# Query products of the first attention: two of 128 rows, or three of 64 rows

## The chip, the cores and the metric

The kernel runs on one core of a Trainium2 chip. The metric is the device time of one execution in microseconds, the median of several runs; before the change it is 1278.06 us (three runs, 1278.04 to 1278.32). Engines are named as in the profile: PE is TensorE with PEld its weight loads, ACT is ScalarE, DVE is VectorE, POOL is GpSimd, SP is the engine that issues DMAs.

## The reference, cut to what matters

Four stages work on x of shape (32, 64, 256): an attention over a context, a mixture of experts, a second attention, a second mixture. The change concerns the first attention, with 8 heads of 64 rows. A batch element is a matrix of 64 rows (the model dimension) by 256 columns (the positions), for x as for the context.

```python
x = x + _L0_xattn_ref(_layernorm(x, axis=-1), ctx_2048, W_q, W_kv, W_out, b_out)
# inside, with xs and cs the transposed x and context:
q = xs @ W_q
k, v = jnp.split(cs @ W_kv, 2, axis=-1)
attn = softmax(einsum('bhqd,bhkd->bhqk', q * 64 ** -0.5, k))
out = einsum('bhqk,bhkd->bhqd', attn, v)
out = out @ W_out + b_out
```

## The kernel before, in words

The weights of queries and keys are multiplied once per head, so that a head's scores are (A^T x)^T c with A a 64 by 64 matrix: `score_w` holds A for four pairs of heads, 128 columns (two heads) by 64 rows, the 64 rows twice, on partitions 0 to 63 and 64 to 127. Products that need the precision of fp32 are made in fp32r from parts: a value is its fp32r rounding (high) plus the rest (low), `score_w[:, pair, 0]` and `[:, pair, 1]`, `ctx_split[..., 0/1]` and `q_split[..., 0/1]`. Three of the four partial products are kept: high high, low high, high low.

A tile is two batch elements b = 0, 1, one on each half of the partitions. There are 16 tiles of 8 steps, a step g is one pair of heads of one b (b = j % 2). The loop body is two tiles (16 steps, `Turns`); the first body, the last body and a tail are unrolled. All order of work is written out by hand: each engine runs its own list and waits on counting semaphores.

What one step does for step number g, by engine:

- GpSimd: `centre_rows`, `scale_rows` make the normalised rows `xn` of a later tile (L338, L345); `part_rows` splits them into `x_split` (L352 high, L356 low); `part_context` splits the context (L328, L331); `normalise` (L364) multiplies the exponentials of a step by the reciprocal sums.
- TensorE, in this order: `score(g)` (L431), twelve products of 64 rows, alternately on the two halves of the partitions; inside it, ahead of the last pair, the waits of `probs_to_turn(g - 4)` for the normalised probabilities and for both copies of the transposes before; `turn_probs(g - 4)` (L448), 16 transposes; in step 7 of a tile `turn_context` (L416) of the next tile; `project(g + 3)` (L406), the query products into `ps_q[:, 0]`, which wait for `x_parted` and for `q_ready` of the product before; `values(g - 5)` (L462). In step 5 of a tile the product comes behind `values` and `output` (L477), the output of the tile before.
- ScalarE: `copy_context` (L514, step 0), `keep_q_high(g + 2)` (L520), `exponents(g - 1)` (L527), `copy_turned` (L536), `copy_heads` (L542, odd steps).
- VectorE: `update` (L601, x gets the output; it waits for the high part of the next query product), `part_q(g + 2)` (L568, the low part), `maxima` (L575), `denominators` (L594, waits for the exponentials), `copy_turned` (L582), `copy_heads` (L588, even steps).

`x_split[:, k, b]` holds, for one b, the high part of its 64 rows on b's own half and the low part of the same rows on the other half. As `score_w` has the same 64 rows on both halves, one product of 128 rows sums high and low of x against the high (then the low) part of the weights: two products per step, with all four partial products.

TensorE's shape is printed with each group as rows*columns of the array: 64*128 for scores and transposes, 128*128 for the query products and for the context's transposes, 128*64 for values and output.

The loop's steps are counted here within a tile as step 0 to 7.

Of the kernel before, what the change touches and what calls it, by code (L numbers as in the profile page):

```python
# [9 lines left out]
ALU = mybir.AluOpType  # L10
# [3 lines left out]
P = 128  # L14
NB = 32
S = 64
D = 256
# [38 lines left out]
def wait(eng, sem, value):  # L56

    if isinstance(value, int) and value <= 0:
        return
    eng.wait_ge(sem, value)  # L60


class Turns:
# [7 lines left out]
    def exists(self, i, j):  # L71
        return not isinstance(i, int) or 0 <= self.body * i + j < self.steps
# [28 lines left out]
E0 = 64  # L101
# [130 lines left out]
UNITS = H0 // 2 * 2  # L232
BODY0 = 2 * UNITS
# [4 lines left out]
def tile_rows(x_all, t):  # L238
    return x_all[:, t, :] if isinstance(t, int) else x_all[:, bass.ds(t, 1), :].rearrange("p a n -> p (a n)")
# [10 lines left out]
def first_attention(nc, ctx_in, ctx_tile, ctx_twice, ctx_loaded, x_all, stats, mean_var, rstd, ident, score_w, out_w, bias0, room, prefetch, zero_picked):  # L250
    with ExitStack() as ctx:
        s = Scope(nc, ctx)
        ctx_split = s.sb("ctx_split", [P, 2, 2, 2, D], F32R)
        one = s.sb("one", [P, 1])
        ctx_T = s.sb("ctx_T", [P, 2, 2, P])
        xn = s.sb("xn", [P, 2, D])

        x_split = s.sb("x_split", [P, 2, 2, D], F32R)
# [13 lines left out]
        ps_q = s.ps("ps_q", [P, 2, D])  # L272
# [7 lines left out]
        x_high = s.sem("x_high")  # L280
        x_parted = s.sem("x_parted")
# [9 lines left out]
        probs_ready = s.sem("probs_ready")  # L291
# [10 lines left out]
        exists = turn.exists  # L302

        def tile_of(i, j):
            return 2 * i + j // UNITS

        with nc.Block() as block:

            @block.sync
            def _(sp):  # L310
                prefetch(sp)
                for n in range(2):
                    zero_picked(sp, n)
                with sp.Fori(1, TILES // 2) as i:
                    for k in range(2):

                        sp.wait_ge(scores_done, UNITS * (2 * i + k - 1))
                        load_context(sp, ctx_in, 2 * i + k, k, ctx_tile, ctx_twice, ctx_loaded)
                        zero_picked(sp, 2 * i + k)

            @block.gpsimd
            def _(pool):
                def part_context(i, j, b):

                    t, k = tile_of(i, j), j // UNITS % 2
                    pool.wait_ge(ctx_loaded[k], 48 * (i + j // BODY0 + 1))
                    wait(pool, scores_done, UNITS * (t - 1))
                    nc.gpsimd.tensor_tensor(ctx_split[:, k, b, 0, :], ctx_twice[:, k, b, :], one[:].to_broadcast([P, D]),  # L328
                                            ALU.mult).then_inc(ctx_high, 1)
                    pool.wait_ge(ctx_high, 2 * t + b + 1)  # L330
                    nc.gpsimd.tensor_tensor(ctx_split[:, k, b, 1, :], ctx_twice[:, k, b, :], ctx_split[:, k, b, 0, :],  # L331
                                            ALU.subtract).then_inc(ctx_parted, 1)

                def centre_rows(i, j):
                    t = tile_of(i, j)
                    wait(pool, x_parted, 2 * (t - 1))
                    mean = mean_var[:, t, 0:1] if isinstance(t, int) else mean_var[:, bass.ds(t, 1), 0:1].rearrange("p a o -> p (a o)")
                    nc.gpsimd.tensor_tensor(xn[:, j // UNITS % 2, :], tile_rows(x_all, t), mean.to_broadcast([P, D]),  # L338
                                            ALU.subtract).then_inc(centred, 1)

                def scale_rows(i, j):
                    t = tile_of(i, j)
                    own = xn[:, j // UNITS % 2, :]
                    pool.wait_ge(centred, t + 1)
                    nc.gpsimd.tensor_tensor(own, own, column(rstd, t).to_broadcast([P, D]), ALU.mult).then_inc(xn_ready, 1)  # L345

                def part_rows(i, j, b):
                    t, k = tile_of(i, j), j // UNITS % 2
                    own, other = slice(b * S, (b + 1) * S), slice((1 - b) * S, (2 - b) * S)
                    pool.wait_ge(xn_ready, t + 1)  # L350
                    wait(pool, q_done, UNITS * (t - 1))
                    nc.gpsimd.tensor_tensor(x_split[own, k, b, :], xn[own, k, :], one[own].to_broadcast([S, D]),  # L352
                                            ALU.mult).then_inc(x_high, 1)
                    pool.wait_ge(x_high, 2 * t + b + 1)

                    nc.gpsimd.tensor_tensor(x_split[other, k, b, :], xn[own, k, :], x_split[own, k, b, :],  # L356
                                            ALU.subtract).then_inc(x_parted, 1)
                    pool.wait_ge(x_parted, 2 * t + b + 1)

                def normalise(i, j):  # L360

                    pool.wait_ge(rden_ready, BODY0 * i + j + 1)
                    p3 = probs[:, j % 4]
                    nc.gpsimd.tensor_tensor(p3, p3, rden[:, j % 4, :].unsqueeze(2).to_broadcast([P, 4, D]),  # L364
                                            ALU.mult).then_inc(probs_ready, 1)

                def step(i, j):
                    if exists(i, j):
                        normalise(i, j)
                    b = j % UNITS - CTX_AT  # L370
                    if b in (0, 1) and exists(i, j - b + UNITS - CTX_AT):
                        part_context(i, j - b + UNITS - CTX_AT, b)
                    if j % UNITS == 6 and exists(i, j + UNITS + 2):
                        centre_rows(i, j + UNITS + 2)
                    if j % UNITS == 7 and exists(i, j + UNITS + 1):
                        scale_rows(i, j + UNITS + 1)
                    for b in range(2):
                        if j % UNITS == 2 + b and exists(i, j + UNITS - 2 - b):
                            pool.wait_ge(probs_ready, BODY0 * i + j + 1)
                            part_rows(i, j + UNITS - 2 - b, b)  # L380

                nc.gpsimd.memset(one[:], 1.0).then_inc(one_made, 1)
                pool.wait_ge(one_made, 1)
                for t in range(2):
                    centre_rows(0, UNITS * t)
                    scale_rows(0, UNITS * t)
                for b in range(2):
                    part_context(0, 0, b)
                pool.wait_ge(ctx_parted, 2)
                for b in range(2):  # L390
                    part_rows(0, 0, b)
                turn.run(pool, step)

            @block.tensor
            def _(pe):
                def project(i, j):

                    t, g, k, b = tile_of(i, j), BODY0 * i + j, j // UNITS % 2, j % 2
                    pe.wait_ge(x_parted, 2 * t + b + 1)
                    wait(pe, q_ready, g)  # L400
                    if (j - 4) % UNITS == 7:
                        wait(pe, ctxT_ready, turn.at_most(tile_of(i, j - 4) + 2, TILES))
                    if (j - 10) % UNITS == UNITS - 1:
                        wait(pe, x_updated, tile_of(i, j - 10) + 1)
                    for part in range(2):
                        last = nc.tensor.matmul(ps_q[:, 0, :], score_w[:, j // 2 % 4, part, :], x_split[:, k, b, :],  # L406
                                                start=(part == 0), stop=(part == 1))
                    last.then_inc(q_done, 1)

                def turn_context(i, j):  # L410
# [71 lines left out]
                def step(i, j):  # L482
                    if exists(i, j):
                        score(i, j)
                    elif exists(i, j - 4):
                        probs_to_turn(i, j - 4)
                    if exists(i, j - 4):
                        turn_probs(i, j - 4)
                    if j % UNITS == 7 and exists(i, j + UNITS):
                        turn_context(i, j + UNITS)  # L490
                    out_now = (j - 6) % UNITS == UNITS - 1 and exists(i, j - 6)
                    if exists(i, j + 3) and not out_now:
                        project(i, j + 3)
                    if exists(i, j - 5):
                        values(i, j - 5)
                    if out_now:
                        output(i, j - 6)
                        if exists(i, j + 3):
                            project(i, j + 3)

                turn_context(0, 0)
                for j in range(3):
                    project(0, j)
# [162 lines left out]
def column(a, t):  # L666
    return a[:, t:t + 1] if isinstance(t, int) else a[:, bass.ds(t, 1)]
# [1839 lines left out]
```

## Time and profile before

| | |
|---|---|
| median of three runs | 1278.06 us |
| profiled execution | 1278.64 us, span 1276.8 us |
| TensorE busy over the span | 1164.9 us (91%), 9974 products |
| TensorE weight loads busy | 973.6 us (76%) |
| VectorE, ScalarE, GpSimd busy | 889.2, 828.1, 755.1 us |
| mean granted TensorE clock | 0.96 |
| the query products L406 | 256, 65.4 us busy, 338 ns mean |
| the first attention | from about 27 us to about 450 us |

The profiled execution takes 1.8 us more than its span, for what lies around it. A timeline merges neighbouring instructions of one group: its start is that of the first, its length reaches to the end of the last. Ends of matmuls are modelled, starts are measured. In square brackets stands the idle time of the engine before the group and what ended it.

### The profile page before, as it was taken

To read this page: it belongs to the slowest core of one execution; us is meant where nothing else is said; L and a number is where in the kernel's file an instruction comes from. 1 tells how busy PE (TensorE), PEld (TensorE's weight loads), DVE (VectorE), ACT (ScalarE), POOL (GpSimd) and SP (SyncE) were. 2 spreads that over 40 slices of the span, in tenths; PEclk is the share of its full clock that TensorE was granted. 3 is DMA by queue.
4 is the path that set the end of the run, shared out by engine and by line. 5 is a ranking of instruction groups with operands and counts; after the bars stand their busy time and mean duration, and the time that the engine had idled before them with its cause. 6 is when DMAs were issued, how large, how long until landed. Compare 5 with 4: busy or idle time off the path is not lost. (4 is left out here: it accounts for less than half of the span.)

```text
span 1276.8 us, 32051 instructions
## 1 busy us (share of the span) xinstructions
PE 1164.9 (91%) x9974; PEld 973.6 (76%) x9974; DVE 889.2 (70%) x1998; ACT 828.1 (65%) x2794; POOL 755.1 (59%) x674
## 2 busy tenths in 40 slices
PE   2999999999999979998679999999999999849993
PEld 1677777777777678777568999899898999849893
DVE  3777778777778654347577778778787778745554
ACT  0888889888888743343466766666666666615552
POOL 2788888888888533005166667576767667441036
PEclk9999999999999959999799999999999999969997
DMA  7941221122111061112000000000000001403356
GB/s 224 306 125 52 78 70 49 49 74 74 49 49 51 2 227 68 58 54 69 8 5 5 10 5 22 6 22 4 21 4 21 8 13 57 114 29 109 109 160 193
DMA packets 76179, 84.66 MB, mean 66 GB/s; under 512 B 7126, under 2 KB 71613, under 8 KB 75830
## 3 DMA queue, kind: packets, MB, share of 16 engines
q1 hardware_dynamic: 71478, 70.98, 17.6%
q0 software_dynamic: 4608, 12.52, 3.2%
q8 instruction: 49, 0.80, 0.3%
q14 instruction: 44, 0.36, 0.1%
HBM read 46.06 MB, written 37.49 MB: 65 GB/s over the span
## 5 line engine op out<-in xcount | busy, mean ns | idle before, releaser
L364 POOL TENSOR_TENSOR probs<-probs,rden 128x1024 f32<-128x1024 f32 x128 | 242.4, 1894 | 67.1 <-DVE rden L594 60.4
L527 ACT ACTIVATE probs<-ps_s,neg_max 128x256 f32<-128x256 f32 x512 | 240.9, 514 | 0.4 <-DVE neg_max L575 0.3
L1722 PE MATMUL a_ps_p<-second_parts,a_rowsT_high 128*128 128x512 f32 x512 | 174.9, 423 | 3.6 <-DVE a_sin L1963 2.2
L1658 POOL TENSOR_TENSOR a_cos<-a_cos,a_sin 128x512 f32<-128x512 f32 x96 | 125.9, 1312 | 69.4 <-DVE a_sin L1963 68.5
L1872 ACT ACTIVATE a_probs<-a_ps_s,a_neg_max 128x128 f32<-128x128 f32 x256 | 90.7, 366 | 107.9 <-DVE a_neg_max L1970 107.9
L575 DVE TENSOR_REDUCE neg_max<-ps_s 128x4 f32<-128x1024 f32 x128 | 155.7, 1216 | 4.4 <-PE ps_s L431 4.3
L431 PEld LDWEIGHTS ps_s<-ctx_split,q_split 64*128 64x128 f32 x1536 | 105.5, 189 | 50.1 <-issue 45.6
L462 PE MATMUL ps_o<-o_w,ctx_T 128*64 128x256 f32 x1024 | 138.8, 392 | 0.6 <-ACT heads L542 0.6
L431 PE MATMUL ps_s<-ctx_split,q_split 64*128 64x256 f32 x1536 | 134.7, 305 | 2.6 <-ACT probs L527 2.6
L527 ACT ACTIVATION_READ_ACCUMULATOR probs<-ps_s,neg_max 128x1 f32 x512 | 125.4, 245 | 0.0
L1668 POOL TENSOR_TENSOR a_probs<-a_probs,a_rden 128x512 f32<-128x512 f32 x64 | 66.7, 1043 | 94.9 <-DVE a_rden L1976 94.7
L1661 POOL TENSOR_TENSOR a_cos<-a_cos,a_inv_rms 128x512 f32<-128x512 f32 x96 | 101.6, 1058 | 7.5
L1722 PEld LDWEIGHTS a_ps_p<-second_parts,a_rowsT_high 128*128 128x128 f32 x512 | 89.6, 193 | 17.3 <-issue 3.0
L1722 PE MATMUL a_ps_p<-second_parts,a_rowsT_low 128*128 128x512 f32 x256 | 101.8, 398 | 0.0
L462 PEld LDWEIGHTS ps_o<-o_w,ctx_T 128*64 128x64 f32 x1024 | 62.3, 136 | 35.0 <-ACT o_w L536 1.0
L568 DVE TENSOR_TENSOR q_split<-ps_q,q_split 128x256 fp32r<-128x256 f32 x128 | 53.6, 419 | 48.9 <-ACT q_split L520 48.8
L582 DVE COPY o_w<-ps_pT 128x512 f32<-128x512 f32 x128 | 86.0, 672 | 1.7 <-PE ps_pT L448 1.7
L448 PE MATMUL ps_pT<-ident,probs 64*128 64x64 f32 x2048 | 85.3, 222 | 1.5 <-DVE o_w L582 1.5
L536 ACT COPY o_w<-ps_pT 128x512 f32<-128x512 f32 x128 | 81.6, 637 | 3.4 <-PE ps_pT L448 3.4
L448 PEld LDWEIGHTS ps_pT<-ident,probs 64*128 64x128 f32 x2048 | 79.9, 138 | 3.1 <-issue 2.7
L406 PE MATMUL ps_q<-x_split,score_w 128*128 128x256 f32 x256 | 65.4, 338 | 13.9 <-POOL x_split L356 6.7
L1953 DVE TENSOR_REDUCE a_mean_sq<-a_square 128x4 f32<-128x512 f32 x96 | 65.4, 682 | 17.6 <-ACT a_square L1843 17.0
(325 smaller groups left out, 3128.6 us busy)
## 6 DMA issues: line engine op xcount, KB each, us to landing
picked_rows<-zero SPq DMA_DIRECT2D x16, 1152.0 KB, 5.0
a_rows<-picked_rows SPq DMA_DIRECT2D x46, 128.0 KB, 2.0
picked_rows<-e_y SPq DMA_DIRECT2D x46, 128.0 KB, 1.7
w<-L_ffn_W SPq DMA_DIRECT2D x4, 1408.0 KB, 11.6
ctx_twice<-ctx SPq DMA_DIRECT2D x32, 128.0 KB, 2.7
x_all<-x SPq DMA_DIRECT2D x4, 512.0 KB, 5.7
ctx_tile<-ctx SPq DMA_DIRECT2D x16, 128.0 KB, 2.1
w<-L_ffn_W SPq DMA_DIRECT2D x2, 1024.0 KB, 15.8
```

Source lines behind the costliest of these rows:

```text
L364: nc.gpsimd.tensor_tensor(p3, p3, rden[:, j % 4, :].unsqueeze(2).to_broadcast([P, 4, D]), ALU.mult).then_inc(probs_ready, 1)
L431: last = nc.tensor.matmul(ps_s[:, j % 2, 2 * r + qb, :], q_split[own, j % 4, qp, qb * P:(qb + 1) * P], ctx_split[own, k, b, cp, :], start= ...
L448: last = nc.tensor.transpose(ps_pT[:, half, 4 * r + 2 * kb + qb, :], probs[own, j % 4, 2 * r + qb, kb * P:(kb + 1) * P], ident[own, own])
L462: last = nc.tensor.matmul(ps_o[r * E0:(r + 1) * E0, :], ctx_T[:, k, kb, b * E0:(b + 1) * E0], probs_T[:, j % 2, r, kb, :], start=(kb == 0) ...
L527: last = nc.scalar.activation(probs[:, j % 4, c, :], ps_s[:, j % 2, c, :], ACT.Exp, bias=neg_max[:, j % 4, c:c + 1], scale=1.0, accum_out= ...
L536: nc.scalar.copy(halves_T[:, j % 2, 0], ps_pT[:, 0]).then_inc(turned_a, 1)
L575: nc.vector.tensor_reduce(neg_max[:, j % 4, :], ps_s[:, j % 2], AX.X, ALU.max, negate=True).then_inc(max_ready, 1)
L582: nc.vector.tensor_copy(halves_T[:, j % 2, 1], ps_pT[:, 1]).then_inc(turned_d, 1)
L1658: nc.gpsimd.tensor_tensor(turned_cos[:, n], turned_cos[:, n], turned_sin[:, n], ALU.add).then_inc(summed_up, 1)
L1661: nc.gpsimd.tensor_tensor(turned_cos[:, n], turned_cos[:, n], inv_rms[:, 2 * (j % 2) + n, :].unsqueeze(2).to_broadcast([P, HG, DH]), ALU.m ...
L1722: last = nc.tensor.matmul(ps_p[n][:], rowsT[r][:, k, source, c, :], weights[w][:, c, :], start=(m == 0), stop=(m == 5))
L1872: last = nc.scalar.activation(probs[:, m, a, :], ps_s[:, a, :], ACT.Exp, bias=neg_max[:, m, a:a + 1], scale=1.0, accum_out=den[:, m, a:a + 1])
```

## The change

`x_split` keeps all 128 rows of a tile as they lie: part 0 is the high part, part 1 the low one, both for b = 0 and b = 1 on their own halves. GpSimd makes them in two operations of 128 rows (`keep_rows_high` in step 2, `part_rows` in step 3 of the tile before) instead of four of 64 rows (two in step 2, two in step 3). `project` makes three products of 64 rows, all on half b of the partitions, in place of two of 128 rows; the product low x by low weights is left out, as it is in the scores. The counts of `x_parted` and `x_high` go from two per tile to one.

```diff
                 def centre_rows(i, j):
                     t = tile_of(i, j)
-                    wait(pool, x_parted, 2 * (t - 1))
+                    wait(pool, x_parted, t - 1)
...
-                def part_rows(i, j, b):
+                def keep_rows_high(i, j):
                     t, k = tile_of(i, j), j // UNITS % 2
-                    own, other = slice(b * S, (b + 1) * S), slice((1 - b) * S, (2 - b) * S)
                     pool.wait_ge(xn_ready, t + 1)
                     wait(pool, q_done, UNITS * (t - 1))
-                    nc.gpsimd.tensor_tensor(x_split[own, k, b, :], xn[own, k, :], one[own].to_broadcast([S, D]),
-                                            ALU.mult).then_inc(x_high, 1)
-                    pool.wait_ge(x_high, 2 * t + b + 1)
-
-                    nc.gpsimd.tensor_tensor(x_split[other, k, b, :], xn[own, k, :], x_split[own, k, b, :],
-                                            ALU.subtract).then_inc(x_parted, 1)
-                    pool.wait_ge(x_parted, 2 * t + b + 1)
+                    nc.gpsimd.tensor_tensor(x_split[:, k, 0, :], xn[:, k, :], one[:].to_broadcast([P, D]), ALU.mult).then_inc(x_high, 1)
+
+                def part_rows(i, j):
+                    t, k = tile_of(i, j), j // UNITS % 2
+                    pool.wait_ge(x_high, t + 1)
+                    nc.gpsimd.tensor_tensor(x_split[:, k, 1, :], xn[:, k, :], x_split[:, k, 0, :], ALU.subtract).then_inc(x_parted, 1)
...
-                    for b in range(2):
-                        if j % UNITS == 2 + b and exists(i, j + UNITS - 2 - b):
-                            pool.wait_ge(probs_ready, BODY0 * i + j + 1)
-                            part_rows(i, j + UNITS - 2 - b, b)
+                    if j % UNITS in (2, 3) and exists(i, j + UNITS - j % UNITS):
+                        pool.wait_ge(probs_ready, BODY0 * i + j + 1)
+                        (keep_rows_high, part_rows)[j % UNITS - 2](i, j + UNITS - j % UNITS)
...
-                for b in range(2):
-                    part_rows(0, 0, b)
+                keep_rows_high(0, 0)
+                part_rows(0, 0)
                 turn.run(pool, step)
...
                     t, g, k, b = tile_of(i, j), BODY0 * i + j, j // UNITS % 2, j % 2
-                    pe.wait_ge(x_parted, 2 * t + b + 1)
+                    pe.wait_ge(x_parted, t + 1)
...
-                    for part in range(2):
-                        last = nc.tensor.matmul(ps_q[:, 0, :], score_w[:, j // 2 % 4, part, :], x_split[:, k, b, :],
-                                                start=(part == 0), stop=(part == 1))
+                    own = slice(b * E0, (b + 1) * E0)
+                    for n, (xp, wp) in enumerate(((0, 0), (1, 0), (0, 1))):
+                        last = nc.tensor.matmul(ps_q[:, 0, :], score_w[own, j // 2 % 4, wp, :], x_split[own, k, xp, :],
+                                                start=(n == 0), stop=(n == 2))
                     last.then_inc(q_done, 1)
```

## Rows read from the trace of the kernel before

**Rows 1.** Windows view, steady stretch: length, busy us of each engine, clock, DMA.
```profile
52.00:412.00 360.00, 355.29 (x4542) 260.74 (x4540) 282.74 (x537) 316.98 (x1199) 305.01 (x258) 1.00 0.22 73
```

**Rows 2.** Timeline of TensorE, ordinary steps: start us, length us, line, operation.
```profile
163.69 0.65 PE L448 MATMUL ps_pT<-ident,probs 64*128 64x64 f32 x16
164.28 0.50 PE L406 MATMUL ps_q<-x_split,score_w 128*128 128x256 f32 x2
164.70 1.08 PE L462 MATMUL ps_o<-o_w,ctx_T 128*64 128x256 f32 x8
165.72 1.10 PE L431 MATMUL ps_s<-ctx_split,q_split 64*128 64x256 f32 x12
166.62 0.69 PE L448 MATMUL ps_pT<-ident,probs 64*128 64x64 f32 x16
```

**Rows 3.** Single lines, 100 to 400 us: duration ns min/median/max, first and last start.
```profile
L406 PE MATMUL ps_q<-x_split,score_w x188: 276/322/393, 101.1 to 397.9; 128*128 128x256 f32 x188
...
L448 PE MATMUL ps_pT<-ident,probs x1508: 213/222/228, 100.4 to 400.0; 64*128 64x64 f32 x189
...
L416 PE MATMUL ps_q<-ident,ctx_tile x24: 272/300/330, 103.9 to 385.8; 128*128 128x128 f32 x24
```

**Rows 4.** Timeline of TensorE's weight loads, the same query product.
```profile
164.27 0.30 PEld L406 LDWEIGHTS ps_q<-x_split,score_w 128*128 128x128 f32 x2
```

**Rows 5.** Timeline of VectorE in these two steps.
```profile
163.67 0.42 DVE L568 TENSOR_TENSOR q_split<-ps_q,q_split 128x256 fp32r<-128x256 f32 x1 [0.61 <-ACT q_split L520]
...
165.51 0.18 DVE L594 RECIPROCAL rden<-den 128x4 f32<-128x4 f32 x1 [0.28 <-ACT probs L527]
165.60 0.67 DVE L582 COPY o_w<-ps_pT 128x512 f32<-128x512 f32 x1
```

**Rows 6.** Timeline of TensorE, steps 0 and 1 of this tile.
```profile
158.43 0.50 PE L406 MATMUL ps_q<-x_split,score_w 128*128 128x256 f32 x2 [0.16 <-DVE q_split L568]
...
159.87 1.14 PE L431 MATMUL ps_s<-ctx_split,q_split 64*128 64x256 f32 x12
160.82 0.68 PE L448 MATMUL ps_pT<-ident,probs 64*128 64x64 f32 x16
```

**Rows 7.** Timeline of TensorE behind the output.
```profile
175.78 0.50 PE L406 MATMUL ps_q<-x_split,score_w 128*128 128x256 f32 x2
176.22 0.98 PE L431 MATMUL ps_s<-ctx_split,q_split 64*128 64x256 f32 x12
177.03 0.65 PE L448 MATMUL ps_pT<-ident,probs 64*128 64x64 f32 x16
177.71 0.50 PE L406 MATMUL ps_q<-x_split,score_w 128*128 128x256 f32 x2
```

**Rows 8.** Timeline of ScalarE and VectorE behind the output.
```profile
176.32 0.37 ACT L520 CAST q_split<-ps_q 128x256 fp32r<-128x256 f32 x1 [1.70 <-PE ps_q L406]
...
176.84 0.48 DVE L601 SCALAR_TENSOR_TENSOR x_all<-ps_q,bias,x_all 128x256 f32 x1 [2.17 <-ACT q_split L520]
...
177.24 0.41 DVE L568 TENSOR_TENSOR q_split<-ps_q,q_split 128x256 fp32r<-128x256 f32 x1
```

**Rows 9.** Timeline of TensorE around the context's transposes.
```profile
155.19 0.44 PE L416 MATMUL ps_q<-ident,ctx_tile 128*128 128x128 f32 x2
155.38 0.48 PE L406 MATMUL ps_q<-x_split,score_w 128*128 128x256 f32 x2
155.79 1.08 PE L462 MATMUL ps_o<-o_w,ctx_T 128*64 128x256 f32 x8
```

**Rows 10.** Timelines of GpSimd, then of TensorE, in the first tile.
```profile
45.16 0.61 POOL L352 TENSOR_TENSOR x_split<-xn,one 64x256 fp32r<-64x256 f32 x1
...
46.66 1.89 POOL L364 TENSOR_TENSOR probs<-probs,rden 128x1024 f32<-128x1024 f32 x1
...
46.82 0.50 PE L406 MATMUL ps_q<-x_split,score_w 128*128 128x256 f32 x2
...
50.09 0.50 PE L406 MATMUL ps_q<-x_split,score_w 128*128 128x256 f32 x2 [0.35 <-POOL x_split L356]
```

## The prediction

> **What bounds the kernel now.** The change touches the first attention alone. I read its steady stretch by engine first, then TensorE's timeline, then the engines that TensorE waits for.
>
> From 52 to 412 us TensorE is busy for 355 of 360 us, ScalarE for 317, GpSimd for 305, VectorE for 283, at a granted clock of 1.00 [rows 1]. So TensorE's order of work sets the time, but ScalarE is close behind. A busy TensorE is also one that changes shape, so starts count for more than busy time. The profile merges a group; the last start in it is start + length - the length of one instruction, which is 0.28 for a product of 256 columns with a hidden load, 0.22 for a transpose, 0.27 for a context transpose [rows 2, 3].
>
> An ordinary step runs score products, 16 transposes, the query product, the values. The last transpose starts at 163.69 + 0.65 - 0.22 = 164.12; the query product follows at 164.28, its second half at 164.28 + 0.50 - 0.28 = 164.50, the values at 164.70 [rows 2, 3]. That is 0.16 + 0.22 + 0.20, together 0.58 us. Transposes among themselves stand 0.06 apart for each pair (16 in 0.43 us between first and last start), so the change from shape 64*128 to 128*128 costs about 0.10 us, and the one from 128*128 to 128*64 another 0.10 (a product streams for about 0.11, the next starts after 0.20).
>
> The loads show what a product costs. The second load of the query product starts 0.11 us after the first (0.30 - 0.19), and its product 0.11 after that; the twelve score products (0.98 us) span 0.70 between first and last start, of which 0.22 is the first interval and 4 x 0.12 the others, in pairs on the two halves of the rows [rows 2 to 4]. So each half takes one product per 0.12 us with its load hidden behind the product before, and a product whose load nothing hides costs 0.11 more at its front. That front is paid after each change of shape, and also wherever the first load waits for a semaphore.
>
> **Who waits.** In the even steps of a tile the product waits for nothing, but the next step's transposes start late. Step 2 of this tile: `part_q` starts 163.67, the reciprocal waits for the exponentials until 165.51, VectorE's copy of the transposes runs 165.60 to 166.27, and only then do the last score pair and the transposes of step 3 go; these start at 166.62, 0.90 after their first score, against 0.81 (176.22 to 177.03) where nothing waits [rows 2, 5, 7]. This chain begins at the values of the step before, so what TensorE gains or loses in an even step by up to about 0.09 us is taken up in the odd one. In step 0, where the context's copy delays the chain, the product waits for `part_q` (158.43), and step 1's transposes wait longer: 160.82 is 0.95 after 159.87, 0.14 late [rows 6].
>
> Two places have no such cushion. Behind the output the query product starts at 175.78, ScalarE keeps its high part at 176.32, VectorE updates x at 176.84 and parts q at 177.24 to 177.65, and the next product goes 0.06 later, at 177.71 [rows 7, 8]. There the product's own end sets the next product. In step 7 TensorE transposes the context in shape 128*128 and the query product follows in the same shape, with its first load already in: last transpose 155.19 + 0.44 - 0.27 = 155.36, product 155.38, values 155.79 [rows 3, 9].
>
> **The change, part by part.** (1) 128 query products of two halves become three products of 64 rows each, all on the same half b. The score products alternate halves; these do not, so they cannot share an interval. Bounds for one of them: 0.06 us (a score product's share, 0.12 for a pair) and 0.22 (no load hidden). I take 0.12, the row for one half.
>
> (2) Ordinary step, product not waiting: the shape stays, so the first load hides behind the last transpose. 0.12 + 0.12 + 0.12 + 0.21 to the values, 0.56 to 0.57 against 0.58. One change of shape less (0.10), one unhidden load less (0.11), a third product more (0.12), and the fp32r load needs 0.12 where a transpose needed 0.06: nearly a draw. Steps 1 and 3 of 14 tiles keep it: 28 x -0.02 = -0.6 us. Even steps give nothing: the product can start only about 0.06 after `part_q`'s end (164.09), hence at 164.15 [rows 5] with its load bare, then 0.55 to the values at 164.70, where they are now.
>
> (3) Product that waits: its first load is bare in both kernels, so 0.22 + 0.12 + 0.21 = 0.55 against 0.43 us, +0.12. In step 0 the lateness of step 1 absorbs it.
>
> (4) Behind the output: the score products keep the shape now, but that gain of about 0.08 ends before `part_q` does. The product ends 0.12 later, so ScalarE, the update, `part_q` and the next product all move by 0.12, and that one is a waiting product, +0.12 again. 14 tiles x 0.24 = +3.4 us.
>
> (5) Step 7: the context's transposes stay 128*128, so a change of shape arises that was not there. A context transpose has twice the columns of a half one and so twice its 0.06 (an estimate, 0.11), the change costs 0.10, then 0.55: 0.76 from the last transpose against 0.43 now, +0.33, taken as 0.32. Below, 0.12 if the change cost nothing. 15 x 0.32 = +4.8 us. The lateness of steps 6 and 7 passes on: ScalarE's next chain starts with `copy_heads` and `copy_context` after these values.
>
> (6) GpSimd: four operations of 64 rows become two of 128. A 64-row one takes 0.61 us as the high part and, between its end (45.77) and the next start (46.66), about 0.7 as the low part [rows 10], and a 128-row one the same if the time goes by columns, so 1.3 us per tile go; at worst, twice as long, none. In the steady part that gives 0: GpSimd idles already [rows 1], and the late waits above are for ScalarE's and VectorE's work. But the low part moves from step 2 to behind the normalisation of step 3. Later tiles don't feel it, for the product that needs it stands behind the output's sixteen products. In the first tile no output lies before: there the low part for b=0 follows the high one (45.16), the normalisation starts at 46.66 and the product at 46.82 [rows 10]. After: high 45.16 to 45.77, normalisation from 45.85 for 1.89, low about 47.8 to 48.55, product at 48.6, +1.8, and +0.12 as it waits. The next step's product, held to 50.09 by the second half's low part, no longer waits and gives back 0.4. Net +1.5 us. In the queue behind the moved operation stands the next normalisation, not late elsewhere.
>
> (7) Start: products 0 to 2 run in series with `part_q`, 0.12 each: +0.3 us.
>
> The new waits (`t+1` on `x_parted`, `t-1` in `centre_rows`) hold back nothing more.
>
> Sum: -0.6 + 3.4 + 4.8 + 1.5 + 0.3 = **+9.4 us**. The profiled execution took 1278.64 (span 1276.8); it would take 1288.0. The shown median is 0.58 below it, so I forecast 1287.5.
>
> The Trainium skill weighs in twice. "TensorEngine Tiling (Array Packing)", Key Properties: changing the tiling mode drains the TensorE. The rows above agree, about 0.10 us each; by that alone one change less per step would speak for this edit. "TensorE: Matmul & The Clock Gate", Part 3, says that a weights load overlaps matmuls in flight only where the row group differs (its Part 2 also allows the background buffer). The trace's loads on one half are hidden; by the stricter rule the third rival below would hold.
>
> **Rivals.** *Changes of shape decide* (faster): 64-row products run beside their neighbours at a score product's share, 0.06, and the copy chain yields. Then the 0.58 us become about 0.39, -0.19 for each of 92 products (of the 128, 15 follow the context, 14 the output, 7 come before the first transposes), -17.5 us; with step 7's change (15 x 0.2) and the first tile +1.5 that is 1265. It decides where a product costs under about 0.08. Against it: all three use one half, and [rows 5] shows the chain that eats every second gain. *Same, but even gains eaten*: 28 x -0.19 = -5.3, +3.0, +1.5, near 1277. *Only part of the cost*: context change hidden, first tile absorbed; 9.4 - 3.0 - 1.5, near 1283. *Loads on one half not hidden*: product spacing 0.22, +0.2 us on each product, less what the chain absorbs, about 1.4 us in each of 15 tiles: 1308. Against it: score products of one half follow each other in 0.12. *The shape doesn't stay the same* between transposes and product: the switch remains, +0.12 in odd steps, 28 x 0.14 = +3.9 on the sum, 1291.4, inside the range.
>
> **How the numbers follow.** About 0.2% (2.6 us) is what a measurement here can tell from no change. Forecast with the shape rival 0.66, part of the cost 0.10, loads bare 0.10, near 1277 0.08, faster 0.06. The likeliest is 1287.5; 1281.5 to 1293 holds it, its unknown terms ((5) down to 0.12 each, (1) up a little) and the partial case, and leaves out both ends. Faster 0.06, within 0.2% 0.08, slower 0.86.
>
> **What would show it.** The query products x3 in shape 64*128, their last start 0.24 after the first when nothing waits and 0.34 when it does; values 0.56 after the last transpose in odd steps; the product after the output's product 0.12 later relative to it; step 7 longer by 0.3 us; the second tile's first product near 48.6 us; GpSimd busy for 20 us less.  It is wrong if three products fit in less than 0.2 us, if the odd steps shrink by over 0.05, or if the step after the output does not grow.

## The result

The changed kernel takes 1286.85 us, the median of four runs (1285.68 to 1287.56), against 1278.19 for the kernel before (four runs); the ratio is 1.0064, with a 95% interval of 1.0047 to 1.0082. It is slower by 8.7 us, where 9.4 were forecast (1287.5). The profiled execution took 1286.39, with a span of 1284.7 in place of 1276.8.

The engines' busy times on the page of the changed kernel, then the query products with their weight loads: line, operation, count | busy us, mean ns | idle time before them.

```profile
PE 1169.1 (91%) x10102; PEld 985.1 (77%) x10102; DVE 889.7 (69%) x1998; ACT 826.7 (64%) x2794; POOL 734.0 (57%) x642
...
L404 PE MATMUL ps_q<-x_split,score_w 64*128 64x256 f32 x384 | 80.5, 317 | 16.5 <-DVE q_split L566 8.2
...
L404 PEld LDWEIGHTS ps_q<-x_split,score_w 64*128 64x128 f32 x384 | 55.7, 194 | 29.4 <-issue 12.2
```
There are 384 products in place of 256, the shape is 64*128 as announced, and GpSimd is busy for 21 us less. TensorE's busy time grew by 4 us only, half of what the kernel lost.

To see where the time went, take the start of each `values` group in TensorE's timeline and subtract the one before. A step s stands here for the time from the values of step s-1 to those of step s, as a mean over tiles 1 to 14, in us (in e1, e3 and e4 one step 4 is left out, which a pause makes 1.0 to 1.3 us longer, see e1). A pair 0/1 is steps 0 and 1 together, 2/3 and 4/5 likewise:

| kernel | 0 | 1 | 2 | 3 | 4 | 5 | 6 | 7 | tile | first values at |
|---|---|---|---|---|---|---|---|---|---|---|
| before | 3.21 | 3.03 | 2.84 | 2.99 | 2.85 | 2.53 | 5.11 | 3.02 | 25.57 | 47.26 |
| after | 3.26 | 2.91 | 2.88 | 2.90 | 2.84 | 2.53 | 5.33 | 3.33 | 25.98 | 49.59 |
| e1 rows together | 3.27 | 2.92 | 2.88 | 2.90 | 2.84 | 2.52 | 5.33 | 3.33 | 25.99 | 48.12 |
| e2 context behind | 3.27 | 2.92 | 2.88 | 2.90 | 2.85 | 2.52 | 5.34 | 3.18 | 25.84 | 49.76 |
| e3 two products | 3.15 | 2.92 | 2.76 | 2.90 | 2.73 | 2.62 | 5.10 | 3.21 | 25.39 | 47.55 |
| e4 third of 128 rows | 3.33 | 3.03 | 2.96 | 2.99 | 2.95 | 2.42 | 5.34 | 3.13 | 26.16 | 48.53 |
| e5 before, copy first | 3.21 | 2.85 | 2.84 | 2.85 | 2.85 | 2.41 | 5.11 | 3.02 | 25.13 | 48.15 |
| e6 after, copy first | 3.26 | 2.82 | 2.88 | 2.81 | 2.85 | 2.41 | 5.33 | 3.33 | 25.69 | 50.02 |
| e7 extra, even steps | 3.26 | 2.92 | 2.99 | 2.82 | 2.96 | 2.42 | 5.33 | 3.33 | 26.03 | 49.36 |
| e8 extra, output | 3.26 | 2.93 | 2.88 | 2.91 | 2.84 | 2.53 | 5.45 | 3.33 | 26.12 | 50.05 |
| e9 after, mended | 3.26 | 2.81 | 2.88 | 2.81 | 2.85 | 2.41 | 5.34 | 3.18 | 25.54 | 47.90 |
| e10 before, copy first | 3.21 | 2.84 | 2.85 | 2.85 | 2.84 | 2.41 | 5.11 | 3.02 | 25.14 | 48.16 |

From before to after the first values come 2.33 us later and the last ones 7.96 us later; behind them nothing changes. Per tile it is +0.23 in step 6, +0.31 in step 7, and -0.06 for each of the pairs 0/1 and 2/3.

TensorE's timeline of the changed kernel, two ordinary steps (they answer to [rows 2]):

```profile
167.60 0.66 PE L446 MATMUL ps_pT<-ident,probs 64*128 64x64 f32 x16
168.07 0.60 PE L404 MATMUL ps_q<-x_split,score_w 64*128 64x256 f32 x3
168.60 1.08 PE L460 MATMUL ps_o<-o_w,ctx_T 128*64 128x256 f32 x8
169.62 1.10 PE L429 MATMUL ps_s<-ctx_split,q_split 64*128 64x256 f32 x12
170.52 0.65 PE L446 MATMUL ps_pT<-ident,probs 64*128 64x64 f32 x15
170.98 0.36 PE L404 MATMUL ps_q<-x_split,score_w 64*128 64x256 f32 x1
170.99 0.22 PE L446 MATMUL ps_pT<-ident,probs 64*128 64x64 f32 x1
171.18 0.39 PE L404 MATMUL ps_q<-x_split,score_w 64*128 64x256 f32 x2
171.51 1.08 PE L460 MATMUL ps_o<-o_w,ctx_T 128*64 128x256 f32 x8
```
The first product starts at 170.98, together with the last transpose (170.99), which is on the other half; the others start 0.20 and 0.31 behind it (171.18 + 0.39 - 0.28 = 171.29), and the values at 171.51. From the last transpose to the values it is 0.52 us; in [rows 2] it was 0.58, and the forecast had 0.56. In the even step (167.60) the last transpose stands at 168.04 and the values at 168.60, 0.56 later. The forecast had `part_q` hold the product there, but in this step it does not. VectorE's row is:

```profile
167.58 0.42 DVE L566 TENSOR_TENSOR q_split<-ps_q,q_split 128x256 fp32r<-128x256 f32 x1 [0.55 <-ACT q_split L518]
```
`part_q` ends at 168.00, and the product starts at 168.07, 0.035 us behind the last transpose, which is on its own half now. In step 2 of every second tile `part_q` ends later; there the product starts 0.055 us behind its end, as forecast, and some 0.10 behind the last transpose.

Behind the output (they answer to [rows 7]):

```profile
179.62 0.39 PE L404 MATMUL ps_q<-x_split,score_w 64*128 64x256 f32 x1
179.63 0.38 PE L429 MATMUL ps_s<-ctx_split,q_split 64*128 64x256 f32 x1
179.84 0.27 PE L404 MATMUL ps_q<-x_split,score_w 64*128 64x256 f32 x1
179.85 0.38 PE L429 MATMUL ps_s<-ctx_split,q_split 64*128 64x256 f32 x1
179.96 0.28 PE L404 MATMUL ps_q<-x_split,score_w 64*128 64x256 f32 x1
...
181.65 0.62 PE L404 MATMUL ps_q<-x_split,score_w 64*128 64x256 f32 x3 [0.23 <-DVE q_split L566]
182.20 1.08 PE L460 MATMUL ps_o<-o_w,ctx_T 128*64 128x256 f32 x8
```
The product starts 179.62, its last part 179.96, 0.34 later; the next product starts 2.03 us behind it, where it was 177.71 - 175.78 = 1.93 in [rows 7], and its values come 0.55 later in place of 0.43. And around the context's transposes (they answer to [rows 9]):

```profile
184.61 0.44 PE L414 MATMUL ps_q<-ident,ctx_tile 128*128 128x128 f32 x2
184.98 0.62 PE L404 MATMUL ps_q<-x_split,score_w 64*128 64x256 f32 x3
185.53 1.08 PE L460 MATMUL ps_o<-o_w,ctx_T 128*64 128x256 f32 x8
```
From the last context transpose (184.61 + 0.44 - 0.27 = 184.78) to the product 0.20, to the values 0.75; in [rows 9] 0.02 and 0.43.

### The profile page after: what moved, and what is told of

Read it like the earlier page. It is cut to its first block and busy times, and to the rows that moved or that the text cites. A ratio compares the mean times of both kernels' runs of the same rounds, so it can differ in the third digit from the quotient of the medians.

```text
span 1284.7 us, 32273 instructions
## 1 busy us (share of the span) xinstructions
PE 1169.1 (91%) x10102; PEld 985.1 (77%) x10102; DVE 889.7 (69%) x1998; ACT 826.7 (64%) x2794; POOL 734.0 (57%) x642
## 5 line engine op out<-in xcount | busy, mean ns | idle before, releaser
L429 PEld LDWEIGHTS ps_s<-ctx_split,q_split 64*128 64x128 f32 x1536 | 112.2, 190 | 45.7 <-issue 42.1
L429 PE MATMUL ps_s<-ctx_split,q_split 64*128 64x256 f32 x1536 | 140.3, 306 | 2.3 <-ACT probs L525 2.3
L404 PE MATMUL ps_q<-x_split,score_w 64*128 64x256 f32 x384 | 80.5, 317 | 16.5 <-DVE q_split L566 8.2
L446 PE MATMUL ps_pT<-ident,probs 64*128 64x64 f32 x2048 | 89.2, 223 | 1.5 <-DVE o_w L580 1.5
L446 PEld LDWEIGHTS ps_pT<-ident,probs 64*128 64x128 f32 x2048 | 83.7, 139 | 3.1 <-issue 2.7
L404 PEld LDWEIGHTS ps_q<-x_split,score_w 64*128 64x128 f32 x384 | 55.7, 194 | 29.4 <-issue 12.2
```

Of the source, the lines that this page charges most:

```text
L404: last = nc.tensor.matmul(ps_q[:, 0, :], score_w[own, j // 2 % 4, wp, :], x_split[own, k, xp, :], start=(n == 0), stop=(n == 2))
L429: last = nc.tensor.matmul(ps_s[:, j % 2, 2 * r + qb, :], q_split[own, j % 4, qp, qb * P:(qb + 1) * P], ctx_split[own, k, b, cp, :], start= ...
L446: last = nc.tensor.transpose(ps_pT[:, half, 4 * r + 2 * kb + qb, :], probs[own, j % 4, 2 * r + qb, kb * P:(kb + 1) * P], ident[own, own])
```

## The experiments

**e1: the two operations on the rows together.**

```diff
-                    if j % UNITS in (2, 3) and exists(i, j + UNITS - j % UNITS):
+                    if j % UNITS == 2 and exists(i, j + UNITS - 2):
                         pool.wait_ge(probs_ready, BODY0 * i + j + 1)
-                        (keep_rows_high, part_rows)[j % UNITS - 2](i, j + UNITS - j % UNITS)
+                        keep_rows_high(i, j + UNITS - 2)
+                        part_rows(i, j + UNITS - 2)
```

> The changed kernel with GpSimd's two operations on the rows made one behind the other in step 2 of a tile, as the four of before began there. Theory (each part costs what its place shows): only the first tile gains, as its second tile's first product no longer stands behind the normalisation of step 3. The first values of step 5 start at about 47.7 us in place of 49.6, and the median falls by 1.5 to 1.9 us, to about 1285.2; all other steps keep their length within 0.02 us. Rival (the order in GpSimd's queue matters in every tile): steps 3 to 6 of each tile change too, by over 0.1 us in each of 15 tiles, and the median moves by 3 us or more, up or down.

Measured: 1286.36 us, ratio 1.0049 to the kernel before (1.0031 to 1.0067). The first values come at 48.12 in place of 49.59, 1.5 us earlier, and the steps of later tiles keep their length. The median hardly shows it (1286.36 against 1286.85, where about 1285.2 was expected). In this execution TensorE paused once, in the middle of the transposes of the second tile's step 4, which took 3.98 us where the thirteen others lie between 2.83 and 2.90.

Waits of the kernel with the rows together, 44 to 70 us (engine, who waited for whom, us, times, longest):

```profile
PE ps_pT L447 <- issue: 0.9, 1, 0.9
```
"Issue" is a wait for nothing that the profile shows. e4 has one of 1.1 us and e3 one of 0.7 us in the same step, the other kernels have none; what it is was not tried. The theory holds at its place (the move cost 1.5 us, in the first tile alone). The forecast of the median did not come out: in the profiled execution the pause gives 1 us of it back, and the rest is within the scatter of the runs (1284.31 to 1287.78).

**e2: the context's transposes behind the product.**

```diff
                     if j % UNITS == 7 and exists(i, j + UNITS):
+                        project(i, j + 3)
                         turn_context(i, j + UNITS)
+                        return values(i, j - 5)
```

> The changed kernel with the context's two transposes behind the query product of step 7, not ahead of it: the product then keeps the shape of the transposes of the probabilities, and the step has two changes of shape in place of three. Theory (the change of shape ahead of the product and its bare load are what step 7 lost): from values to values step 7 takes 3.14 us in place of 3.33, 15 times -0.19, the median is 1284.0. Rival (step 7 lost its time by the third product and the 64 rows as such): 3.33 stays within 0.05 and so does the median within 1 us.

Measured: 1285.05 us, ratio 1.0049 (1.0033 to 1.0065). Step 7 takes 3.18 in place of 3.33, all others the same. So the change of shape and the bare load did stand ahead of this product; the rival (no change) falls. The gain is 0.15, not 0.19.

**e3: without the third product.**

```diff
-                    for n, (xp, wp) in enumerate(((0, 0), (1, 0), (0, 1))):
+                    for n, (xp, wp) in enumerate(((0, 0), (1, 0))):
...
-                                                start=(n == 0), stop=(n == 2))
+                                                start=(n == 0), stop=(n == 1))
```

> The changed kernel without its third product (the high part of x by the low part of the weights is left out, so the output isn't the reference's). Theory (a product on one half costs 0.12 us, the end of the product behind the output sets the next): values to values, step 6 with the output takes 5.09 us in place of 5.33, step 7 3.21 in place of 3.33, steps 1 and 3 0.12 less each, steps 2 and 4 hardly less, as the copies of the transposes hold the step behind them. Together -0.6 us in each of 15 tiles and -0.3 at the start, a median near 1277.7. Rival (the third product runs beside other work and the loss lies in the shape): under -0.2 us per tile, a median above 1283.

Measured: 1278.72 us, ratio 0.9994 (0.9985 to 1.0004), so as fast as the kernel before (1277.7 was expected). The profiled execution holds two losses that are not of the products: the pause in one step 4 (see e1) and, in the first tile, a step 6 of 4.22 us at a lower clock (see the last section). Per tile it is 0.18 us faster than the kernel before. Step 6 5.10 (-0.23), step 7 3.21 (-0.12), the pair 0/1 -0.12, the pair 2/3 -0.12, the pair 4/5 -0.02; 25.98 - 25.39 = 0.59 us per tile, where 0.6 was expected. The third product is 0.12 us long wherever TensorE's own work sets the time, twice that in the step behind the output, and the rival falls.

**e4: a third product in the old shape.**

```diff
+                    nc.tensor.matmul(ps_q[:, 0, :], score_w[:, j // 2 % 4, 0, :], x_split[:, k, b, :], start=True, stop=True)
                     for part in range(2):
```

> The kernel before with a redundant third product of 128 rows ahead of its two (it is overwritten): the count of the change in the shape of before. Theory (the third product costs 0.12 us wherever TensorE does not wait, and 0.24 behind the output; the shape alone gives back 0.1 to 0.2 in odd steps and costs 0.2 in step 7): steps 1 and 3 +0.12 each, steps 2 and 4 hardly, behind the output +0.24, step 7 +0.12; +0.65 us per tile and +0.3 at the start, a median near 1288.3, so about as slow as the change. Rival (the count of products is free, the shape costs all): within 1 us of 1278.2.

Measured: 1289.73 us, ratio 1.0078 (1.0061 to 1.0095). Step 6 +0.24, step 7 +0.12; pairs 0/1 and 2/3 +0.12 and +0.11, the pair 4/5 nothing; 0.59 per tile. So with three products in both, the shape alone gives back 0.18 and 0.17 in the pairs 0/1 and 2/3, nothing in 4/5 and step 6, and costs 0.20 in step 7. The third product is the loss, and the shape, over a whole tile, a gain of 26.16 - 25.98 = 0.18 us.

**e5: VectorE's copy first, in the kernel before.** This takes away what makes the transposes of odd steps wait.

```diff
-                    if exists(i, j - 1):
-                        denominators(i, j - 1)
                     if exists(i, j - 4):
                         copy_turned(i, j - 4)
+                    if exists(i, j - 1):
+                        denominators(i, j - 1)
```

> The kernel before with VectorE's copy of the transposes ahead of the reciprocal that waits for the exponentials; nothing else. Theory (the copy that stands behind that wait holds the transposes of the next step, which is the cushion between even and odd steps): values to values, steps 1, 3 and 5 lose the lateness, 0.14, 0.1 and 0.09 us, the even steps stay; -0.3 us in each of 15 tiles, 4.5 us less than the kernel before of the same runs, so 0.9965 of it. Rival (ScalarE's copy or the probabilities of GpSimd hold the transposes just as long): steps 1, 3 and 5 keep their length within 0.03 us, or grow, as the reciprocals come 0.67 us later and GpSimd with them.

Measured: 1272.52 us, ratio 0.9947 (0.9933 to 0.9960), faster than both kernels.

Timeline of VectorE and TensorE in that kernel, steps 2 and 3 (they answer to [rows 5] and [rows 2]):

```profile
162.57 1.22 DVE L575 TENSOR_REDUCE neg_max<-ps_s 128x4 f32<-128x1024 f32 x1
...
163.70 0.68 DVE L582 COPY o_w<-ps_pT 128x512 f32<-128x512 f32 x1
...
164.28 0.99 PE L431 MATMUL ps_s<-ctx_split,q_split 64*128 64x256 f32 x12
164.30 0.17 DVE L594 RECIPROCAL rden<-den 128x4 f32<-128x4 f32 x1
...
165.11 0.66 PE L448 MATMUL ps_pT<-ident,probs 64*128 64x64 f32 x16
```
The copy L582 follows the maxima at once (163.70), the reciprocal comes behind it, and the transposes start 0.83 us after their first score (165.11 - 164.28), not 0.90 [rows 2]. Step 1 loses 0.19, step 3 0.15, step 5 0.12 us, more than the 0.14, 0.1 and 0.09 expected: I had counted the late start only, but transposes that are late also stand further apart (0.69 in place of 0.65, [rows 2]). In these tiles the later reciprocals cost nothing; the first values come 0.9 us later than before, of which more under (7).

**e6: the same in the changed kernel.** The diff is that of e5.

> The changed kernel with the same exchange on VectorE. Theory: steps 3 and 5 lose their 0.09 us, step 1 0.1, and the even steps keep 2.83 to 2.91: -0.28 us in 15 tiles, about 1283 against 1286.9, so still 8 us behind the kernel before with the exchange: the change loses its 0.4 us per tile behind the output and in step 7, where no cushion was. Rival (the cushion hid a gain of the new product in the even steps): with it gone the changed kernel gains over 0.2 us per tile more than the kernel before does.

Measured: 1284.09 us, ratio 1.0038 (1.0026 to 1.0050). Steps 1 and 3 fall to 2.82 and 2.81, 0.03 and 0.04 below those of e5; step 2 stays at 2.88, 0.03 above. With the cushion gone the change costs 25.69 - 25.13 = 0.56 us per tile, not less but more than the 0.41 with it. So no gain was hidden in the even steps; the rival falls.

**e7 and e8: a redundant product in one place.** In e7 under `(j - 3) % UNITS in (2, 4)`, in e8 under `(j - 3) % UNITS == 5`:

```diff
+                    if (j - 3) % UNITS in (2, 4):
+                        nc.tensor.matmul(ps_q[:, 0, :], score_w[own, j // 2 % 4, 0, :], x_split[own, k, 0, :],
+                                         start=True, stop=True)
                     for n, (xp, wp) in enumerate(((0, 0), (1, 0), (0, 1))):
```

> The changed kernel with a redundant product ahead of the three in steps 2 and 4 of each tile (it is overwritten). Theory (even steps have a cushion of about 0.09 us in the step behind): step 2 +0.12, step 3 -0.09, step 4 +0.12, step 5 -0.09, so +0.06 us per tile and +0.9 in all, about 1287.8. Rival (no cushion, TensorE's work adds up): +0.24 us per tile, +3.6, 1290.5.

Measured: 1288.59 us, ratio 1.0077 (1.0062 to 1.0093). Step 2 +0.12, step 3 -0.08, step 4 +0.12, step 5 -0.11: of 0.24 us of more work per tile 0.05 arrive. The cushion is there, and as large as forecast. The median itself, 1288.59, lies between theory (1287.8) and rival (1290.5); the steps decide.

> The changed kernel with a redundant product ahead of the three behind the output (step 5's product) alone. Theory (the end of this product sets the high part, the update of x, the low part and so the next product): from the values of step 5 to those of step 6 5.45 us in place of 5.33, 14 times +0.12, about 1288.5, though TensorE stands idle in step 6. Rival (the pause in step 6 takes it up): no change.

Measured: 1291.42 us, ratio 1.0093 (1.0077 to 1.0108). Step 6 takes 5.45, +0.12, though TensorE pauses in it. So the product's end sets the next product there. The median rose by 4.6 us where 1.7 were expected: 2.2 of it lie in the first tile's step 6, see the last section.

**e9: the changed kernel, mended.** The diffs of e1, e2 and e5 together.

> The changed kernel with three mends: GpSimd's two operations on the rows together in step 2, the context's transposes behind the query product, VectorE's copy ahead of the reciprocal. Theory (the terms add, each at its own place): from e6's tile of 25.69 us step 7's -0.15 goes, 25.54; the first values start near 48.1 us and nothing of the first tile's wait for GpSimd is left. 15 x -0.15 and -1.9 at the start against e6, so near 1280.0, still 7 us behind the kernel before with the copy first (25.13 per tile), because +0.23 behind the output and +0.15 in step 7 stay. Rival (the losses of the change are only where these mends are): within 2 us of the kernel before with the copy first.

Measured: 1277.66 us, ratio 0.9993 (0.9984 to 1.0002), and a tile of 25.54 us. The terms add as forecast in the tile; the median came out 2.3 us lower. Against e6's profile the attention's last values come 5.8 us earlier, where 4.1 was expected; 1.5 of it is the first tile's step 6, which e6 ran at a lower clock (4.38 us, 2.90 here, see the last section). The stretch from the last values to the end of the span, which no edit touches, took 829.4 us here and 832.0 in e6, but this profiled execution is also 2.0 below the kernel's median. Beside it e10, on the same chip:

> The kernel before with VectorE's copy first again, on the chip of the mended changed kernel: 0.9947 of the kernel before, as in e5, some 6.5 us less; tile 25.13 us.

Measured: 1272.27 us, ratio 0.9947 (0.9934 to 0.9961). The kernel before with the copy first stays the best, 5.4 us ahead of the mended changed kernel, with 0.39 us of the 0.40 per tile in steps 6 and 7 (5.11 against 5.34, 3.02 against 3.18). The rival (within 2 us) falls.

## Why the prediction was right, point by point

The two large terms, (4) and (5), came as forecast, by the mechanism that was forecast. Two smaller ones did not: (2) gained three times its forecast, and the start and first tile came to the forecast sum with both of its parts off, which is luck. The terms of the sum, forecast and measured (from the table: per-tile differences times their count):

| term | forecast us | measured us |
|---|---|---|
| (2) ordinary steps, pairs 0/1 and 2/3 | -0.6 | 14 x -0.125 = -1.8 |
| (4) behind the output | +3.4 | 14 x 0.227 = +3.2 |
| (5) context's transposes | +4.8 | 15 x 0.314 = +4.7 |
| (6) and (7) start and first tile | +1.8 | +2.3 - 0.4 = +1.9 |
| sum | +9.4 | +8.0 (span +7.9) |

(1) One product on one half costs 0.12 us: e3 and e4 show 0.12 where TensorE's own work sets the time. The stricter rule of the Trainium skill ("TensorE: Matmul & The Clock Gate", Part 3: a load is hidden only behind another row group) would have made it 0.22; in this trace it does not hold (second and third product 0.11 apart, 171.18 and 171.29).

(2) Mis-sized. The first load was taken to wait for the last transpose, but it waits for the last one on its own half only, so product and last transpose start together (0.52 us to the values, not 0.56), as the timeline above shows. That takes late transposes, whose halves run 0.04 us apart; in e6, where nothing delays them, the odd steps gain 0.03 against e5. The gain is 0.06 per pair in place of 0.02. Steps 1 and 3 themselves shrank by 0.12 and 0.09, over the 0.05 that I had named as a sign of being wrong. Of this 0.06 is the product; the rest is the cushion, which takes up what steps 0 and 2 grew (0.05 and 0.03). The last of the three products starts 0.31 behind the first also where nothing waits, not 0.24: the first one starts early.

(3) In step 0 +0.12 was forecast and +0.05 came. In the timelines `part_q` ends 0.13 us ahead of this product before and 0.05 after; why is open. Step 1 took up the rest, as forecast.

(4) Right, in mechanism and size; e8 shows the mechanism by adding the same 0.12.

(5) Right in size. e2 shows that half of it (0.15 of 0.31) goes with the order of the two operations; 0.12 is the third product (e3).

(6) Right in the place and not quite in size: the move of the low part costs the first values 1.5 us (e1), and the step behind gives back 0.4, so 1.1 net where 1.5 were forecast. GpSimd's rows of the changed kernel (they answer to [rows 10]):

```profile
46.30 1.89 POOL L362 TENSOR_TENSOR probs<-probs,rden 128x1024 f32<-128x1024 f32 x1 [0.33 <-DVE rden L592]
48.27 0.72 POOL L356 TENSOR_TENSOR x_split<-xn,x_split 128x256 fp32r<-128x256 f32 x1
```
The normalisation waited for a reciprocal and started at 46.30, not at 45.85, so the low part ended at 48.99 and the product went at 49.04, where 48.6 was forecast.

(7) Mis-sized, or hit by something else. What is left of the later first values after e1, 48.12 - 47.26 = 0.86 us, is more than the 0.3 forecast. At the start TensorE's instructions stayed long for some 5 us more in the changed kernel. Timeline of TensorE, step 4 of the first tile, the kernel before, then the changed one, then e5:

```profile
42.97 0.98 PE L431 MATMUL ps_s<-ctx_split,q_split 64*128 64x256 f32 x12 [0.78 <-ACT probs L527]
```
```profile
43.22 1.65 PE L429 MATMUL ps_s<-ctx_split,q_split 64*128 64x256 f32 x12 [0.59 <-ACT probs L525]
```
```profile
42.60 1.65 PE L431 MATMUL ps_s<-ctx_split,q_split 64*128 64x256 f32 x12 [0.35 <-ACT probs L527]
```
Twelve scores take 0.98 us in the first and 1.65 in the others. The windows view gives a granted clock of 1.00 for 42 to 46 us in all three, but 1.65 is what twelve scores take in e6 at 51.93, where the granted clock is 0.57. The traces' records of the clock begin only at 41.5 us in the kernel before, at 46.9 in the changed one, at 47.0 in e5 and 46.8 in e10, at full speed each time, and the view counts what lies ahead of the first record as full speed. Twelve scores start 1.24 us apart from first to last before that time and 0.70 after it where nothing waits, so these stretches ran at the lower level (1.2 GHz). e5 and e10 have the two products of before, and their first values still come 0.9 us later than before (48.15 and 48.16). So the longer stretch at the lower clock can make up the 0.86 without the third product; as e5 and e10 also move the copy, this is not shown, and why the clock rose later stays open.

## What to carry to other kernels

Price a change of the array's shape with all that it brings: with the weights load that it bares it was worth 0.15 to 0.20 us here (e2, e4), and one more product costs 0.12. So saving a change by adding a product is nearly a draw (0.06 us gained per pair of ordinary steps), and a loss where the product waits anyway or the change only moves to another place. Then ask of each place whether something absorbs the difference; here the two places without a cushion made the difference between a draw and 8 us. The larger find lay in what the odd steps waited for: an engine's own order (a copy behind a wait for another engine's result) was worth 6.5 us.

## What the runs showed of the hardware

**Products on the two halves overtake each other.** Behind the output of the changed kernel:

```profile
179.62 0.39 PE L404 MATMUL ps_q<-x_split,score_w 64*128 64x256 f32 x1
179.63 0.38 PE L429 MATMUL ps_s<-ctx_split,q_split 64*128 64x256 f32 x1
...
180.54 0.22 PE L446 MATMUL ps_pT<-ident,probs 64*128 64x64 f32 x1
180.54 0.28 PE L429 MATMUL ps_s<-ctx_split,q_split 64*128 64x256 f32 x1
180.60 0.23 PE L446 MATMUL ps_pT<-ident,probs 64*128 64x64 f32 x1
180.66 0.28 PE L429 MATMUL ps_s<-ctx_split,q_split 64*128 64x256 f32 x1
```
A score product, which stands behind all three query products in the program, starts 0.01 us after the first of them, and a transpose starts at 180.54, before score products that stand ahead of it (180.66). The Trainium skill ("TensorE: Matmul & The Clock Gate", Part 3) has matmuls strictly in order of start and end; across the two row groups this trace shows another order. It brought the scores nothing here, since the next product waits for `part_q`.

**In the first tile the clock fell around the longer pauses.** In the kernel of e6 TensorE waited 1.77 us for GpSimd's low part, and the windows of its profile (length, busy us and count of TensorE, granted clock, DMA) show what came next:

```profile
46.00:50.00 4.00, 2.23 (x32) 1.00 1.09 253
50.00:54.00 4.00, 4.00 (x38) 0.57 1.10 362
```
```profile
49.47 0.62 PE L404 MATMUL ps_q<-x_split,score_w 64*128 64x256 f32 x3 [1.77 <-POOL x_split L356]
50.02 1.97 PE L460 MATMUL ps_o<-o_w,ctx_T 128*64 128x256 f32 x8
51.93 1.65 PE L429 MATMUL ps_s<-ctx_split,q_split 64*128 64x256 f32 x12
```
The granted clock falls to 0.57 of full speed over 50 to 54 us, so half speed (1.2 GHz) for most of it, and the values take 1.97 us in place of 1.08, the scores 1.65 in place of 0.98. In e8 the wait was 1.51 us, the granted clock was 0.50 over 50 to 54 us, and step 6 took 5.08 us where the changed kernel took 2.89; in the profiled execution that is most of what it lost beyond its 14 outputs. In e3 TensorE stood still for 1.48 us until 47.12, the granted clock was 0.57 over 48 to 52 us, and step 6 took 4.22. In the changed kernel the same wait was 1.11 us, in e7 1.15, and the clock stayed at 1.00. Each is one profiled execution, and the kernels differ in more than the pause, so that the pause is the cause is not shown.
